# A scan's levels issued in two halves: product and update of each level per batch of 256 tokens, and a new order of the steps

## The chip, the core and the metric

One core of a Trainium2 chip. The metric is the device time of one execution of the kernel, in microseconds (us); a smaller time is better. The engines are TensorE (PE; PEld is its weight load), VectorE (DVE), ScalarE (ACT), GpSimd (POOL) and SyncE (SP), which issues most of the DMAs.

## What is computed

16 sequences of 256 tokens, 128 features, fp32. The block is an attention part, gated linear attention with a decay, and a mixture of 8 experts, 2 for each token. Cut to what matters:

```python
h = layernorm(x) * (1 + ca) + sa
q, k, v = silu(h @ wq), sigmoid(h @ wk), h @ wv
f = 1 - k                                     # the decay; its sign follows from f - 0.5
S_t = S_(t-1) * exp(log f_t) + k_t v_t        # scan over 256 tokens
o_t = scale * q_t S_t
x = x + ga * (normed(o * sigmoid(h @ wg1 @ wg2)) @ wo)

h = layernorm(x) * (1 + cb) + sb
top 2 of softmax(h @ Wg), renormed
y = sum over both of score * (relu(h @ W1[e] + b1[e]) @ W2[e] + b2[e])
x = x + gb * y
```

## The kernel before

The tokens are worked in 8 groups of 512, that is, 2 sequences (called batches b) or 4 tiles of 128 tokens. For each group the scan is done as a tree. `level0` multiplies keys and queries inside each token, and levels 1 to 7 double the length of a block each time: at level i the block is m = 2^(i-1) long. The step `level.n.i` is a product on TensorE: for each of the 4 tiles of group n, keys of the tile times the queries of the second halves of its blocks, into PSUM L0 or L1 in turn (line 812). The step `carry.n.i` is VectorE's update after it: it multiplies the queries of second halves and the keys of first halves by the decay across the block, in one instruction over 512 columns (line 608), and makes the decays of the next level from pairs of this one's (`compound`, line 560). Level 7 has two updates of 128 columns (lines 616, 617). The step `copy.n.i` puts the product under a mask into the attention matrix `at` (line 627; levels 6 and 7 are copied by ScalarE, lines 463 to 468). Level i + 1 needs the update of level i and, for its PSUM, the copy of level i - 1. Behind the levels come `cross` (across the tiles of a batch), `mix` (times the values), `og` (gate), `stats2`, `turn2`, `onT`, `out` (with `wog`, output weights scaled by GpSimd), `x2`, `stats3`, `h2`, `turn3`, `logits`, `choose`, `rank` and `place`, which together give each token its two experts. All of these go through PSUM A0.

The experts run over chunks of groups: [0], [1, 2], [3, 4], [5, 6], [7]. When the last group of a chunk is placed, `table` (VectorE) gives each token its row (row_idx, line 731); then `scatter.n.i` (GpSimd, indirect DMAs, line 409, two for each tile of group n) writes the rows of h2 to DRAM, sorted by expert. A chunk's rows are worked in duos of two tiles: 8, 12, 12, 12, 8 duos, numbered 0 to 51 over the chunks. Of a duo, `load` (SP) reads its rows, `tr` transposes them (TensorE, line 882), `xT` copies (ScalarE), `up` and `relu` are the first product, `down` the second, `evict` copies it (ScalarE, line 501) and `store` (SP) writes it. `wload` (SP) brings the weights of the tiles whose expert is known only from the table (`numbers` reads it into SP's registers). `gather.n.i` (GpSimd, line 419, two for each tile) brings both rows of each token back when every store of the chunk has landed; `part`, `both` and `final` combine them and `outstore` writes them.

The order is written out in the list ORDER: each engine runs its own steps in the order of this list, one behind the other, and waits on semaphores. A step is name.group.index or name.duo. A wait thus holds everything behind it on its engine. Functions at L757 (`mm`) and L761 (`turn`) issue nearly all matmuls, so tiles tell them apart: L are the levels, A the steps through A0, F keys, queries and values, MT, MU and MD the experts' three steps. An fp32 matmul shows as two in the trace: a level's 4 are 8.

In the list before, each level of a group is one step each of level, carry and copy. Around the places that matter here it reads (parts left out):

```
level0.3 vg.3.0 og.2 ... level.3.1 ... carry.3.1 down.1 ... copy.3.1 level.3.2 ... out.2
... down.19 load.25 xT.21 vg.7.0 evict.19 qraw.7 rstd.6.2 store.19 ... level0.7 ... level.7.1
gather.1.0 ... gather.2.0 table.3 ... gather.2.1 ... scatter.5.0 ... scatter.6.3 ... gather.2.2
... rstd.7.1 ... turn2.7 ... wog.7 ... down.29 load.35 xT.31 out.7
```

## Time and profile before

| | |
|---|---|
| median of 3 runs | 373.88 us (373.81 to 374.17) |
| the profiled execution | 375.06 us, of which the span from first to last instruction is 373.0 us |
| mean granted TensorE clock | 0.870 of full |
| busy, share of the span | TensorE 79%, its weight load 71%, VectorE 55%, ScalarE 41%, GpSimd 47% |
| HBM | 35.44 MB read, 15.96 MB written |

Busy shares are means over stages with different limits. The slices of the page show TensorE's load over the time, and its granted clock (a 9 is 90% or more, of a mean between the two levels of 1.2 and 2.4 GHz). A line of the timeline gives the start, the time, the engine, the line of the kernel, the operation, out<-in with the shape, and how many instructions are merged; in square brackets is how long the engine had been idle and what ended that.

### The profile page before, as it was taken

The page shows a single profiled execution, that of the slowest core. Times are in us where ns is not written, and L with a number is a line of the kernel's source. Part 1 is how long each engine was busy: PE and PEld are TensorE (multiplying, and loading weights), DVE is VectorE, ACT ScalarE, POOL GpSimd, SP SyncE. Part 2 cuts the span into 40 slices and gives each one's busy share as a digit, 9 for nine tenths or more (in the row PEclk, how much of TensorE's full clock was granted, in tenths as well). Part 3 has the DMA queues.
Part 4 walks back from the last instruction along what each step waited for, and adds up shares of the span by engine and source line. Part 5 has one row for each costly group of instructions (what it writes and reads, how often), then busy time and mean ns, then how long its engine had stood idle before and what let it go on. Part 6 is the DMA issues. An engine that isn't in the chain of part 4 may idle for free.

```text
span 373.0 us, 6924 instructions
## 1 busy us (share of the span) xinstructions
PE 295.9 (79%) x2101; PEld 266.2 (71%) x2101; DVE 205.1 (55%) x812; ACT 152.2 (41%) x472; POOL 173.6 (47%) x214
## 2 busy tenths in 40 slices
PE   4678759967999978998899599997986978798400
PEld 1365758666899877678789499997986977788400
DVE  2586397678389777657978445685224432020222
ACT  1323101401635730344364337654663665475411
POOL 4410031372023188781108861377776577417771
PEclk9978585865899998599899969999998999899955
DMA  5399200012225013144421924184954799748531
GB/s 142 119 397 385 118 28 0 17 63 81 84 67 170 18 56 93 46 109 137 112 80 35 330 99 122 57 224 132 318 171 128 192 302 293 191 130 267 127 77 42
DMA packets 52259, 51.84 MB, mean 139 GB/s; under 512 B 5552, under 2 KB 39936, under 8 KB 51712
## 3 DMA queue, kind: packets, MB, share of 16 engines
q1 hardware_dynamic: 47984, 42.63, 36.8%
q0 software_dynamic: 4096, 8.40, 7.9%
q10 hardware_dynamic: 144, 0.39, 0.4%
q8 instruction: 17, 0.28, 0.3%
q14 instruction: 18, 0.15, 0.1%
HBM read 35.44 MB, written 15.96 MB: 138 GB/s over the span
## 4 chain that ended last, share of the span: by engine, by line
PE 30%; POOL 21%; issue 17%; DVE 12%; DMA 11%; SPq 4%; ACT 3%; POOLq 0%; ACTq 0%; DVEq 0%
POOL rows_in L409 9%; PE L L757 8%; POOL back L419 8%; PE MD L757 7%; PE MU L757 5%; DMA back<-rows_out,row_idx 4%; PE F L757 4%; PE A L757 3%; DMA rows_out<-ysb 3%; DMA x_sb<-in_L_attn_x_dram 3%; POOL rstd L387 3%; DVE stat L550 2%; DVE qk L608 2%; SPq L328 2%; PE MT L882 1%
## 5 line engine op out<-in xcount | busy, mean ns | idle before, releaser
L409 POOL DMA_INDIRECT rows_in<-h,row_idx x64 | 66.2, 1035 | 57.6 <-DVE row_idx L731 39.7
L757 PE MATMUL L<-qk 128*128 128x64 f32 (+3 forms) x480 | 73.3, 306 | 19.0 <-DVE qk L608 16.8
L757 PEld LDWEIGHTS L<-qk 128*128 128x128 f32 (+2 forms) x480 | 67.5, 220 | 26.7 <-DVE qk L608 20.0
L419 POOL DMA_INDIRECT back<-rows_out,row_idx x64 | 62.3, 973 | 36.2 <-issue 32.6
L385 POOL TENSOR_TENSOR var_eps<-mean_var,eps 128x4 f32<-128x4 f32 x24 | 6.3, 263 | 94.2 <-DVE mean_var L555 94.1
L608 DVE TENSOR_TENSOR qk<-qk,decay 128x512 f32<-128x512 f32 x48 | 33.9, 706 | 22.4 <-PE L L757 22.2
L495 ACT ACTIVATE hid<-MU,wbuf 128x128 f32<-128x128 f32 x118 | 33.9, 368 | 29.2 <-PE MU L757 29.0
L757 PE MATMUL MD<-wbuf,hid 128*128 128x128 f32 x236 | 38.5, 287 | 4.7 <-ACT ysb L501 4.7
L741 DVE SCALAR_TENSOR_TENSOR both<-back,score,part 128x128 f32<-128x128 f32 x32 | 9.1, 346 | 58.3 <-ACT part L506 58.3
L757 PE MATMUL MU<-xT,wbuf 128*128 128x128 f32 x236 | 34.3, 288 | 7.0 <-issue 4.7
L757 PEld LDWEIGHTS MD<-wbuf,hid 128*128 128x128 f32 x236 | 32.9, 202 | 5.9 <-issue 5.9
L757 PEld LDWEIGHTS MU<-xT,wbuf 128*128 128x128 f32 x236 | 30.2, 198 | 9.1 <-issue 5.3
L501 ACT ACTIVATE ysb<-MD 128x256 f32<-128x256 f32 (+1 forms) x52 | 19.5, 374 | 40.8 <-PE MD L757 30.3
L495 ACT ACTIVATE hid<-MU,w_own 128x128 f32<-128x128 f32 x80 | 22.8, 369 | 15.8 <-PE MU L757 15.8
L488 ACT ACTIVATE xT<-MT 128x256 f32<-128x256 f32 (+1 forms) x52 | 19.8, 382 | 17.9 <-PE MT L882 17.8
L757 PE MATMUL MD<-w_own,hid 128*128 128x128 f32 x160 | 25.8, 285 | 1.3 <-ACT hid L495 1.2
L387 POOL TENSOR_TENSOR rstd<-var_eps,minus_half 128x4 f32<-128x4 f32 x24 | 25.6, 1067 | 1.9
L757 PE MATMUL MU<-xT,w_own 128*128 128x128 f32 x160 | 22.6, 286 | 1.9 <-ACT xT L488 1.1
L757 PE MATMUL MD<-ident,wbuf 128*128 128x128 f32 x118 | 23.4, 280 | 0.0
L757 PEld LDWEIGHTS MD<-w_own,hid 128*128 128x128 f32 x160 | 21.9, 199 | 1.9 <-ACT hid L495 1.9
L757 PEld LDWEIGHTS MU<-xT,w_own 128*128 128x128 f32 x160 | 20.4, 198 | 4.0 <-issue 2.3
L627 DVE COPY_PREDICATED at<-level_mask,L 128x256 f32<-128x256 int32 x40 | 21.7, 543 | 0.0
(140 smaller groups left out, 520.6 us busy)
## 6 DMA issues: line engine op xcount, KB each, us to landing
wbuf<-in_L_ffn_packed_dram SPq DMA_DIRECT2D x59, 257.5 KB, 3.5
xs<-rows_in SPq DMA_DIRECT2D x47, 128.0 KB, 2.7
rows_out<-ysb SPq DMA_DIRECT2D x47, 128.0 KB
rows_in<-zeros SPq DMA_DIRECT2D x8, 384.0 KB, 12.2
w_own<-in_L_ffn_packed_dram SPq DMA_DIRECT2D x1, 2060.0 KB, 17.0
x_sb<-in_L_attn_x_dram SPq DMA_DIRECT2D x8, 256.0 KB, 3.2
out_dram<-res SPq DMA_DIRECT2D x8, 256.0 KB, 2.7
ga_t<-mod_rows_dram SPq DMA_DIRECT2D x1, 1024.0 KB, 4.6
```

Of the source, the lines that this page charges most:

```text
L328: _, experts[n] = nc.values_load_multi_w_load_instructions(table[0:1, n, 0:TILES[n] - E], engines=(mybir.EngineType.SP,), min_val=0, max_v ...
L387: pool.tensor_tensor(rstd[:, i], var_eps[:, i], minus_half[:], ALU.pow).then_inc(rstd_ready[i], 1)
L409: pool.indirect_dma_start(out=rows_in[chunk % 2], out_offset=bass.IndirectOffsetOnAxis(ap=row_idx[:, n, i, k:k + 1], axis=0), in_=h2[:, n ...
L419: pool.indirect_dma_start(out=back[:, n % 2, i, k], out_offset=None, in_=rows_out[chunk], in_offset=bass.IndirectOffsetOnAxis(ap=row_idx[: ...
L488: act.activation(xT[:, p, 0:size(n) * P], MT[:, 0:size(n) * P], ACT.Copy).then_inc(xT_ready, 1)
L495: last = act.activation(hid[:, p, k, j], MU[:, o:o + P], ACT.Relu, bias=weights(n, k)[:, B1_AT + j:B1_AT + j + 1])
L501: act.activation(ysb[:, p, 0:size(n)], MD[:, 0:size(n) * P].rearrange("p (k d) -> p k d", k=size(n)), ACT.Copy).then_inc(evicted, 1)
L550: last = dve.bn_stats(stat[:, i, t], src[:, t])
L608: dve.tensor_tensor(part_view, part_view, over_two.unsqueeze(3).to_broadcast([D, 2, blocks, m]), ALU.mult).then_inc(carried[i + 1], 1)
L627: dve.copy_predicated(dst, msk, src).then_inc(level_copied[i], 1)
L741: last = dve.scalar_tensor_tensor(both[:, t], back[:, p, t, 1], score[:, n, 1, t:t + 1], part[:, t], ALU.mult, ALU.add)
L757: return pe.matmul(o, lhsT, rhs, start=start, stop=stop)
```

## The change

Each level's product and update become two steps, one for each batch. The index of `level` and `carry` is now 2 * level + batch: level.3.5 is level 2 of group 3, batch 1. The product of a batch covers two tiles, and the update of a batch 256 columns; the decays' `compound` follows the update of batch 1. The semaphores `carried` and `level_ps` count batches. The masked copies still take both batches at once and wait for both. Level 0, cross and mix are as they were.

The order list is a new one. Steps of a group's chain stand further ahead of the experts' steps than before: level0.7 stands when down.16 has been issued on TensorE (before: down.19), cross.7 behind down.22 (before: down.26), cross.3 behind down.3 (before: down.4), and table.3 behind down.20 (before: down.21). On GpSimd, gather.2.0 and gather.2.1 have gone from ahead of scatter.5.0 to behind scatter.6.3, rstd.7.1 and wog.7, scatter.7 goes ahead of gather.4.0, and some rstd and wog have traded places with one scatter. On SP, xload.4, 5 and 6 stand a step or two earlier, numbers.1 earlier, numbers.2 behind wload.15, numbers.3 ahead of wload.25 and wload.26, and numbers.4 ahead of wload.39.

The new list around the same places (parts left out):

```
... carry.3.2 rstd.2.2 carry.3.3 load.7 level.3.4 copy.3.1 xT.3 level.3.5 up.3 carry.3.4 carry.3.5 copy.3.2
level0.7 vg.7.0 og.6 tr.19 vgc.7.0 level.7.2 ... level.7.3 ... vg.7.1 ... level.7.7 ... tr.21 down.19 carry.7.7
gather.1.0 ... table.3 gather.1.2 ... gather.1.3 ... scatter.5.0 ... scatter.6.3 ... rstd.7.1 ... down.28
store.27 relu.29 wog.7 gather.2.0 out.7 load.32 ... up.30
```

The diff without the list:

```diff
@@ -280,10 +291,11 @@
 
         SCATTERED = [16 * NT * TOP * sum(len(g) for g in CHUNKS[n % 2:n + 1:2]) for n in range(len(CHUNKS))]
 
-        def halves(p, m, first_q, first_k, blocks):
+        def halves(p, b, m, blocks):
+
             base = qk[p][:]
-            return bass.AP(tensor=base.tensor, offset=first_q,
-                           ap=[list(base.ap[0]), [GROUP + first_k - first_q, 2], [2 * m, blocks], [1, m]])
+            return bass.AP(tensor=base.tensor, offset=b * T + m,
+                           ap=[list(base.ap[0]), [GROUP - m, 2], [2 * m, blocks], [1, m]])
 
         block = ctx.enter_context(nc.Block())
 
@@ -443,7 +455,7 @@
                 elif step == "kf":
                     act.wait_ge(k_ps, n + 1)
                     wait(act, cross_ps, n - 1)
-                    wait(act, carried[1], n - 1)
+                    wait(act, carried[1], NB * (n - 1))
                     act.activation(qk[p][:, 1], F1[:], ACT.Sigmoid)
                     act.activation(f[:, p], F1[:], ACT.Sigmoid, scale=-1.0).then_inc(f_ready, 1)
                 elif step == "qsig":
@@ -457,13 +469,13 @@
                     act.activation(gate[:, p, 2 * i:2 * i + 2], vg[:, :, D:2 * D], ACT.Sigmoid)
                     act.activation(v[:, p, 2 * i:2 * i + 2], vg[:, :, 0:D], ACT.Copy).then_inc(vg_copied[i], 1)
                 elif step == "copy6":
-                    act.wait_ge(level_ps[6], n + 1)
+                    act.wait_ge(level_ps[6], NB * (n + 1))
                     act.wait_ge(level_copied[5], n + 1)
                     ps = LEVEL_PS[6].rearrange("p (c t) -> p c t", c=NT)
                     act.activation(at[0:32, p, :, 32:64], ps[0:32, :, 0:32], ACT.Copy)
                     act.activation(at[64:96, p, :, 96:128], ps[64:96, :, 32:64], ACT.Copy).then_inc(level_copied[6], 1)
                 elif step == "copy7":
-                    act.wait_ge(level_ps[7], n + 1)
+                    act.wait_ge(level_ps[7], NB * (n + 1))
                     ps = LEVEL_PS[7].rearrange("p (c t) -> p c t", c=NT)
                     act.activation(at[0:64, p, :, 64:128], ps[0:64], ACT.Copy).then_inc(level_copied[7], 1)
                 elif step == "ct":
@@ -588,7 +600,7 @@
                     dve.wait_ge(a_ready, n + 1)
                     wait(dve, cross_ps, n - 1)
                     compound(p, 0)
-                    dve.tensor_tensor(qk[p][:, 0], qraw[:, p], decay[p][0][:], ALU.mult).then_inc(carried[1], 1)
+                    dve.tensor_tensor(qk[p][:, 0], qraw[:, p], decay[p][0][:], ALU.mult).then_inc(carried[1], NB)
                 elif step == "copy0":
                     if n == 0:
                         dve.wait_ge(setup_pool, POOL_SETUP["masks"])
@@ -597,28 +609,27 @@
                     dve.tensor_tensor(at[:, p], L0[:].rearrange("p (c t) -> p c t", c=NT),
                                       ident[:].unsqueeze(1).to_broadcast([P, NT, P]), ALU.mult).then_inc(level_copied[0], 1)
                 elif step == "carry":
-                    m = 1 << (i - 1)
-                    dve.wait_ge(level_ps[i], n + 1)
-                    dve.wait_ge(carried[i], n + 1)
-                    wait(dve, compounded, (LEVELS - 2) * n + min(i - 1, LEVELS - 2))
-                    if i < LEVELS:
-                        blocks = GROUP // (2 * m)
-                        part_view = halves(p, m, m, 0, blocks)
-                        over_two = decay[p][i - 1][:].rearrange("p (b two) -> p two b", two=2)
+                    level, b = divmod(i, NB)
+                    m = 1 << (level - 1)
+                    dve.wait_ge(level_ps[level], NB * n + b + 1)
+                    dve.wait_ge(carried[level], NB * n + b + 1)
+                    wait(dve, compounded, (LEVELS - 2) * n + min(level - 1, LEVELS - 2))
+                    if level < LEVELS:
+                        blocks = T // (2 * m)
+                        part_view = halves(p, b, m, blocks)
+                        over_two = decay[p][level - 1][:, b * T // m:(b + 1) * T // m].rearrange("p (b two) -> p two b", two=2)
                         dve.tensor_tensor(part_view, part_view, over_two.unsqueeze(3).to_broadcast([D, 2, blocks, m]),
-                                          ALU.mult).then_inc(carried[i + 1], 1)
-                        if i < LEVELS - 1:
-                            compound(p, i).then_inc(compounded, 1)
+                                          ALU.mult).then_inc(carried[level + 1], 1)
+                        if level < LEVELS - 1 and b == NB - 1:
+                            compound(p, level).then_inc(compounded, 1)
                     else:
-                        over_four = decay[p][i - 1][:].rearrange("p (b four) -> p b four", four=4)
-                        q2 = qk[p][:, 0].rearrange("p (b c m) -> p b c m", b=NB, c=4)[:, :, 3]
-                        k1 = qk[p][:, 1].rearrange("p (b c m) -> p b c m", b=NB, c=4)[:, :, 0]
-                        dve.tensor_tensor(q2, q2, over_four[:, :, 2:3].to_broadcast([D, NB, m]), ALU.mult)
-                        dve.tensor_tensor(k1, k1, over_four[:, :, 1:2].to_broadcast([D, NB, m]),
-                                          ALU.mult).then_inc(carried[8], 1)
+                        over_four = decay[p][level - 1][:, 4 * b:4 * b + 4]
+                        q2, k1 = qk[p][:, 0, b * T + 3 * m:b * T + 4 * m], qk[p][:, 1, b * T:b * T + m]
+                        dve.tensor_tensor(q2, q2, over_four[:, 2:3].to_broadcast([D, m]), ALU.mult)
+                        dve.tensor_tensor(k1, k1, over_four[:, 1:2].to_broadcast([D, m]), ALU.mult).then_inc(carried[8], 1)
                 elif step == "copy":
                     m = 1 << (i - 1)
-                    dve.wait_ge(level_ps[i], n + 1)
+                    dve.wait_ge(level_ps[i], NB * (n + 1))
                     dve.wait_ge(level_copied[i - 1], n + 1)
                     dst = at[:, p].rearrange("p c (b two m) -> p c b two m", two=2, m=m)[:, :, :, 1]
                     src = LEVEL_PS[i].rearrange("p (c b m) -> p c b m", c=NT, m=m)
@@ -810,21 +821,22 @@
                         last = mm(L0[:, tok], qk[p][:, 1, tok], qraw[:, p, tok])
                     last.then_inc(level_ps[0], 1)
                 elif step == "level":
-                    m = 1 << (i - 1)
-                    pe.wait_ge(carried[i], n + 1)
-                    if i == 1:
+                    level, b = divmod(i, NB)
+                    m = 1 << (level - 1)
+                    pe.wait_ge(carried[level], NB * n + b + 1)
+                    if level == 1:
                         wait(pe, level_copied[7], n)
                     else:
-                        pe.wait_ge(level_copied[i - 2], n + 1)
-                    rows = {6: 96, 7: 64}.get(i, P)
-                    for t in range(NT):
+                        pe.wait_ge(level_copied[level - 2], n + 1)
+                    rows = {6: 96, 7: 64}.get(level, P)
+                    for t in range(b * TB, (b + 1) * TB):
                         tok = slice(t * P, (t + 1) * P)
                         q_second = qk[p][:, 0, tok].rearrange("p (b two m) -> p b two m", two=2, m=m)[:, :, 1]
-                        last = mm(LEVEL_PS[i][0:rows, t * P // 2:(t + 1) * P // 2].rearrange("p (b m) -> p b m", m=m),
+                        last = mm(LEVEL_PS[level][0:rows, t * P // 2:(t + 1) * P // 2].rearrange("p (b m) -> p b m", m=m),
                                   qk[p][:, 1, t * P:t * P + rows], q_second)
-                    last.then_inc(level_ps[i], 1)
+                    last.then_inc(level_ps[level], 1)
                 elif step == "cross":
-                    pe.wait_ge(carried[8], n + 1)
+                    pe.wait_ge(carried[8], NB * (n + 1))
                     pe.wait_ge(level_copied[6], n + 1)
                     for b in range(NB):
                         s, t = slice(2 * b * P, (2 * b + 1) * P), slice((2 * b + 1) * P, (2 * b + 2) * P)
```

## Rows read from the trace of the kernel before

**Rows 1.** The page's part 1, the whole execution: engine, busy us, share of the span, instructions.

```profile
PE 295.9 (79%) x2101; PEld 266.2 (71%) x2101; DVE 205.1 (55%) x812; ACT 152.2 (41%) x472; POOL 173.6 (47%) x214
```

**Rows 2.** Stretches: us, busy us (instructions) of PE, PEld, DVE, ACT, POOL, granted clock, DMA share, GB/s.

```profile
20.00:130.00 110.00, 93.48 (x587) 81.39 (x586) 80.03 (x318) 35.52 (x102) 25.04 (x32) 0.78 0.33 116
130.00:168.00 38.00, 32.15 (x203) 28.05 (x201) 25.53 (x101) 11.76 (x34) 30.90 (x33) 0.82 0.26 75
168.00:253.00 85.00, 77.50 (x622) 73.38 (x622) 58.73 (x248) 41.14 (x130) 36.46 (x42) 0.94 0.46 134
253.00:331.00 78.00, 64.12 (x519) 60.79 (x518) 24.55 (x97) 43.62 (x149) 49.64 (x52) 0.96 0.70 207
```

**Rows 3.** The chain of waits, in order of time: start us, us, what.

```profile
128.91 0.74 POOL rows_in L409
...
167.40 0.72 POOL wog L399
```

**Rows 4.** Waits of GpSimd, whole execution: who waited for whom, us in total, times, longest.

```profile
POOL rows_in L409 <- DVE row_idx L731: 39.7, 3, 16.9
```

**Rows 5.** Timeline of TensorE at levels 6, 7 of group 0 and level 4 of group 1.

```profile
36.55 1.02 PE L757 MATMUL L<-qk 128*96 128x64 f32 x8 [1.66 <-DVE qk L608]
38.35 1.12 PE L757 MATMUL L<-qk 128*64 128x64 f32 x8 [0.79 <-DVE qk L608]
...
55.30 1.97 PE L757 MATMUL L<-qk 128*128 128x64 f32 x8 [3.70 <-DVE qk L608]
```

**Rows 6.** Waits of VectorE from 20 to 130 us.

```profile
DVE qk L608 <- PE L L757: 13.0, 14, 2.6
...
DVE qk L616 <- PE L L757: 1.6, 2, 1.2
```

**Rows 7.** VectorE's groups by shape, whole execution: count, busy us, mean ns, idle us before.

```profile
L608 DVE TENSOR_TENSOR qk<-qk,decay 128x512 f32<-128x512 f32 x48 | 33.9, 706 | 22.4 <-PE L L757 22.2
...
L560 DVE TENSOR_TENSOR decay<-decay 128x256 f32<-128x256 f32 x8 | 3.4, 429 | 0.8
...
L616 DVE TENSOR_TENSOR qk<-qk,decay 128x128 f32<-128x128 f32 x8 | 2.3, 292 | 6.3 <-PE L L757 6.3
```

**Rows 8.** Timeline of VectorE, 74.9 to 76 us.

```profile
74.97 0.45 DVE L560 TENSOR_TENSOR decay<-decay 128x256 f32<-128x256 f32 x1
75.34 0.72 DVE L591 TENSOR_TENSOR qk<-qraw,decay 128x512 f32<-128x512 f32 x1
75.98 0.68 DVE L597 TENSOR_TENSOR at<-L,ident 128x512 f32<-128x512 f32 x1
```

**Rows 9.** Timeline of TensorE at the first duo of chunk 1.

```profile
164.90 0.38 PE L882 MATMUL MT<-ident,xs 128*128 128x128 f32 x2
```

**Rows 10.** Timeline of TensorE at the start of group 7's levels, and at out.7.

```profile
238.17 1.03 PE L757 MATMUL F<-w_in,hT 128*128 128x256 f32 x4
...
240.06 1.16 PE L757 MATMUL L<-qraw,qk 128*128 128x128 f32 x8
...
242.62 1.00 PE L757 MATMUL L<-qk 128*128 128x64 f32 x8
...
282.58 1.73 PE L757 MATMUL A<-wog,onT 128*128 128x128 f32 x8 [4.43 <-POOL wog L399]
```

**Rows 11.** Timeline of GpSimd, 241 to 355 us.

```profile
241.42 1.09 POOL L419 DMA_INDIRECT back<-rows_out,row_idx  x1 [1.87 <-DMA rows_out<-ysb]
...
252.05 0.95 POOL L419 DMA_INDIRECT back<-rows_out,row_idx  x1 [0.30 <-issue]
...
257.06 1.00 POOL L409 DMA_INDIRECT rows_in<-h,row_idx  x1 [0.30 <-issue]
...
281.72 0.71 POOL L399 TENSOR_TENSOR wog<-won_c,ga_t 128x256 f32<-128x256 f32 x1
...
333.90 0.95 POOL L419 DMA_INDIRECT back<-rows_out,row_idx  x1 [11.29 <-issue]
...
354.88 0.95 POOL L419 DMA_INDIRECT back<-rows_out,row_idx  x1 [0.94 <-issue]
```

More of the change, by code:

```diff
@@ L59 @@
-relu.13 level.6.2 wog.5 scatter.3.1 down.12 xT.14 carry.6.2 wload.15 copy.6.2 store.11 out.5 evict.12 wload.16
-scatter.3.2 level.6.3 x2.5 store.12 load.17 up.14 load.18 stats3.5 xload.7 tr.15 scatter.3.3 relu.14 down.13 load.19
-xT.15 up.15 evict.13 wload.17 carry.6.3 rstd.5.2 copy.6.3 tr.16 store.13 relu.15 level.6.4 stats1.7 scatter.4.0
-down.14 xT.16 carry.6.4 h2.5 level.6.5 evict.14 wload.18 scatter.4.1 copy.6.4 up.16 store.14 carry.6.5 turn3.5
-copy.6.5 relu.16 level.6.6 scatter.4.2 h2T.5 tr.17 carry.6.6 down.15 copy6.6 xT.17 scatter.4.3 logits.5 evict.15
@@ L69 @@
-copy0.7 level.7.1 evict.20 wload.24 turn3.6 carry.7.1 store.20 gather.1.1 up.22 h2T.6 copy.7.1 tr.23 relu.22 logits.6
-load.27 gather.1.2 down.21 xT.23 choose.6 level.7.2 evict.21 wload.25 gather.1.3 score.6 rank.6 carry.7.2 store.21
-up.23 place.6 tr.24 gather.2.0 table.3 relu.23 down.22 load.28 xT.24 level.7.3 evict.22 wload.26 gather.2.1 copy.7.2
-up.24 part.1 store.22 carry.7.3 numbers.3 tr.25 down.23 relu.24 copy.7.3 scatter.5.0 both.1 xT.25 level.7.4 final.1
-evict.23 up.25 scatter.5.1 carry.7.4 tr.26 relu.25 down.24 copy.7.4 wload.27 xT.26 scatter.5.2 level.7.5 evict.24
@@ new lines @@
+stats2.4 level.5.3 turn2.4 tr.8 copy0.5 onT.4 rstd.4.1 load.12 carry.5.2 xT.8 carry.5.3 part.0 up.8 copy.5.1 wog.4
+level.5.4 relu.8 both.0 level.5.5 out.4 carry.5.4 carry.5.5 tr.9 level.5.6 x2.4 xT.9 load.13 level.5.7 up.9 stats3.4
+xload.6 tr.10 relu.9 down.8 load.14 xT.10 up.10 evict.8 wload.12 copy.5.2 rstd.4.2 carry.5.6 tr.11 store.8 relu.10
+carry.5.7 down.9 load.15 copy.5.3 h2.4 xT.11 level.5.8 evict.9 wload.13 level.5.9 stats1.6 turn3.4 store.9 up.11 h2T.4
+carry.5.8 rstd.6.0 carry.5.9 level.5.10 relu.11 copy.5.4 level.5.11 final.0 logits.4 carry.5.10 tr.12 outstore.0
@@ new lines @@
+down.10 carry.5.11 xT.12 load.16 copy.5.5 choose.4 level.5.12 evict.10 wload.14 level.5.13 up.12 copy6.5 carry.5.12
+store.10 carry.5.13 score.4 level.5.14 norm1.6 relu.12 level.5.15 rank.4 tr.13 carry.5.14 copy7.5 down.11 carry.5.15
+load.17 xT.13 place.4 table.2 cross.5 evict.11 wload.15 turn1.6 ct.5 up.13 hT.6 store.11 mix.5 relu.13 scatter.3.0
+numbers.2 keys.6 og.5 stats2.5 queries.6 kf.6 scatter.3.1 turn2.5 qsig.6 tr.14 vg.6.0 onT.5 qraw.6 rstd.5.1 xT.14
+down.12 load.18 decays.6 vgc.6.0 wog.5 level0.6 evict.12 wload.16 scatter.3.2 out.5 copy0.6 store.12 level.6.2 x2.5
@@ new lines @@
+down.18 load.24 xT.20 up.20 evict.18 carry.7.5 rstd.6.2 store.18 copy.7.2 level.7.7 relu.20 carry.7.6 tr.21 down.19
+carry.7.7 load.25 h2.6 xT.21 level.7.8 copy.7.3 evict.19 turn3.6 carry.7.8 store.19 level.7.9 h2T.6 level.7.10
+carry.7.9 up.21 copy.7.4 carry.7.10 logits.6 relu.21 gather.1.0 level.7.11 choose.6 level.7.12 tr.22 down.20 xT.22
+load.26 carry.7.11 gather.1.1 score.6 copy.7.5 rank.6 carry.7.12 evict.20 wload.24 level.7.13 place.6 level.7.14
+store.20 copy6.7 up.22 table.3 gather.1.2 tr.23 relu.22 down.21 load.27 gather.1.3 xT.23 carry.7.13 numbers.3 up.23
@@ new lines @@
+gather.3.1 down.33 load.39 xT.35 place.7 outstore.2 up.35 evict.33 table.4 wload.37 gather.3.2 tr.36 relu.35 down.34
+store.33 load.40 xT.36 gather.3.3 up.36 evict.34 wload.38 tr.37 store.34 relu.36 down.35 load.41 scatter.7.0 numbers.4
+xT.37 up.37 evict.35 tr.38 relu.37 down.36 scatter.7.1 xT.38 part.3 up.38 scatter.7.2 tr.39 evict.36 wload.39 both.3
+relu.38 down.37 store.35 final.3 xT.39 wload.40 scatter.7.3 tr.40 xT.40 store.36 tr.41 wload.41 evict.37 load.42
+gather.4.0 up.39 load.43 store.37 down.38 outstore.3 relu.39 gather.4.1 xT.41 load.44 up.40 evict.38 wload.42 down.39
```

123 lines of the change are left out of this document (62 added, 61 removed).

## The prediction

> **What bounds the kernel now.** I read first the busy times of the whole execution: TensorE has 296 of 373 us, VectorE 205, GpSimd 174 [rows 1], so no engine is full from end to end. The table of stretches then divides the time [rows 2]. From 20 to 130 us, with four groups' chains and the first experts, TensorE has 93 of 110 us at a mean granted clock of 0.78 and VectorE 80. From 130 to 168 GpSimd has 31 of 38. From 168 to 253 TensorE has 77.5 of 85 at 0.94, so that is a TensorE stretch. From 253 to 331 the DMA share is highest (0.70), with TensorE at 64 of 78. What comes after 331 is the last experts and the gathers of groups 5, 6 and 7.
>
> The chain of waits says which of these are handed on. At 128.91 it passes from the vector work to the scatters of groups 1 and 2, and it stays on GpSimd until the scaled output weights (wog) of group 4 at 167.40 [rows 3]. The waits of GpSimd show why: its scatters stood 39.7 us in three waits for row_idx, that is, for the table of a chunk [rows 4]. So everything up to 130 us is worth what it moves table.1. Table.1 follows group 2's choice, and that lies in VectorE's and TensorE's queues among the levels of group 3. The levels of groups 0 to 3 are thus the path.
>
> In a level, TensorE multiplies all four tiles (8 matmuls), then VectorE updates 512 columns. Bare, at the high clock, that is 1.80 us from one level's start to the next (36.55 to 38.35), of which the product is 1.02 us; at the low clock (1.2 of the two levels 1.2 and 2.4 GHz) the product is 1.97 us [rows 5]. In 20 to 130 us VectorE waited 14 times for a product of a level ahead of an update, 13.0 us, and twice, 1.6 us, ahead of the last one [rows 6].
>
> **The change, part by part.** The sum is made against the profiled execution: span 373.0 us, time 375.06 us, which is 2.06 us around the span. The median of the runs is 373.88 us, 1.18 us less than the profiled one; differences are carried over to it as they are.
>
> *Half products.* An update of batch 0 may start when two of four tiles are done. Each of the 16 waits of [rows 6] can shrink by half a product: 0.5 us at the high clock, up to 1.0 at the low one [rows 5]. Some waits are shorter than that, some products are at the low clock; I take 16 x 0.51 = 8.2 us gained in groups 0 to 3. Bounds: 14.6 us if all of them go, 4 us if half of them are set by other products that stand ahead in TensorE's queue.
>
> *Half updates.* An update of 512 columns takes 706 ns, a TENSOR_TENSOR of 256 columns 429 ns [rows 7], so two cost 858: 0.15 us more a level. By start-to-start times the 256-column one takes 75.34 - 74.97 = 0.37 and the 512-column one 75.98 - 75.34 = 0.64 [rows 8], two against one 0.10 us more. Level 7 had two of 128 columns at 292 ns [rows 7] and gets four of 64; a straight line through 429 and 292 gives an estimate of 0.22 us each, 0.30 us more. A group costs 6 x 0.10 to 0.15 + 0.30 = 0.9 to 1.2 us; I take 1.08, and 4.3 us for four groups, all of it on the path, as VectorE is some 80 of 110 us busy there.
>
> The row shows a fixed part in each vector instruction: halving 706 ns leaves 429, not 353. The Trainium skill, VectorE: DVE Perf Modes, section "The TRN2 errata — SBUF-src ops pay a fixed extra latency per instruction", states this rule and advises tiles of 512 or more elements, so it speaks against this change; by its formula (N + 151) / 0.96 the halves would take 424 ns and a level cost 0.16 us more, against 0.10 to 0.15 here. The trace agrees.
>
> *Half products' own cost.* No row shows a level's product stopped in the middle. Next to other products a wait costs nothing (0, taken, as both halves normally stand side by side in the queue); from a stop a level takes 1.02 us and inside a full queue 1.00 [rows 5, 10], so the nearest rows give 0.02 us; if a stop empties the engine every time, a matmul's 0.2 us x 56 = 11 us is the far end. It isn't below nothing, since no matmul is removed.
>
> *Chains ahead of experts, early.* Group 3's output product (out.2) stands before down.1 where it stood behind it; at table.1 the last product down issued is down.3, not down.4. Of experts' work that stood ahead of levels, some 1 us (0 to 2) leaves the path. Table.1 comes 8.2 - 4.3 + 1.0 = 4.9 us earlier.
>
> *130 to 168.* Between table.1 (128.91) and wog.4 (167.40) GpSimd does the same 16 scatters, 8 gathers and reciprocal roots [rows 3]; only single roots are moved by one scatter. These 38.5 us stay, and tr.8, at 164.90 [rows 9], with them. A faster chain 4 waits here for wog.4. Nothing more is won or lost; the 4.9 us pass through.
>
> *168 to 253.* TensorE is short of full by 7.5 us [rows 2]; its work is the same. I take 0.5 us of gain (0 to 3). The load of x for group 7 keeps its place behind store.12 on SP. On SP, numbers.3 is moved ahead of wload.25 and wload.26, which then wait for table.3; the duos 22 to 24 on TensorE cover that.
>
> *GpSimd at 241 to 282.* gather.2.0 and gather.2.1 go behind scatter.6. They lie between 252.05 and 257.06 [rows 11], so the scatters of groups 5 and 6 could begin 5.0 us earlier. But gather.1 waits for the store of duo 19, at 241.42 [rows 11], and in the new order group 7's level 0, its two products vg and three levels stand ahead of down.19 on TensorE, which were behind it: 1.16 + 2 x 1.03 + 3 x 1.00 = 6.2 us [rows 10]. gather.1 then begins at 247.6 and, 10.6 us long (241.42 to 252.05), ends at 258.3. scatter.5 starts there and not at 257.06: 1.2 us later. Bounds: 5.0 us earlier (duo 19 not late), 3 us later.
>
> *253 to 331.* wog.7 stood behind gather.2.2, and out.7 held TensorE for 4.43 us until it had come [rows 10, 11]. Now wog.7 follows scatter.6.3 at once, about 2.3 us sooner, but TensorE also meets out.7 a duo earlier. Duos 29 to 31 are left over to fill the time until chunk 3's rows are loaded. I take 2.0 us gained (0 to 4.4). Then 12 duos of chunk 3 and 8 of chunk 4, as before; the gathers of groups 5 and 6 follow chunk 3's last store from 333.90 on and reach to those of group 7 at 354.88 nearly without a gap [rows 11]. That tail is the same 39 us.
>
> The sum: -8.2 + 4.3 - 1.0 - 0.5 + 1.2 - 2.0 = -6.2 us. Profiled 375.06 - 6.2 = 368.9 us; median 373.88 - 6.2 = 367.7 us. With each term within its bounds, and not all at one end, this case gives 362 to 372 us.
>
> **The rivals.**
>
> *Duo 19's store is late (slower).* Place: down.19, behind four levels of group 7. If TensorE takes those levels at the chain's pace, 1.80 us instead of 1.00 [rows 5], three of them cost 2.4 us more, and scatter.5 comes 3.6 us later, not 1.2. Chunk 3 and the tail follow. If then the waits on products shrink by only 4 us, the half updates (4.3 us) eat that, and out.7's wait stays: 373.88 + 3.6 + 0.3 = 377.8 us. It decides from the point at which the store lands more than 5.0 us later than table.1's gain has brought it forward. For it: GpSimd has no gap between 241.42 and 282 [rows 11]. Against it: TensorE can do experts between the halves.
>
> *VectorE is the bound (no change).* In the levels VectorE does update, compound and copy in one queue. If its other work already fills the products' shadow, the change is carried out without doing what it says, TensorE waiting for it as before: 4.3 us gained, 4.3 spent, the rest -0.5 + 1.2 - 1.0: 373.6 us. For it: the 80 us of VectorE in 110 [rows 2]. Against it: the 14.6 us of waits.
>
> *The clock comes back too (much faster).* Shorter stops of TensorE between half products keep the granted clock at 2.4 GHz more of the time. At 0.78 over 110 us [rows 2], 24 us of product time are lost; a third of that is 8 us more: 359.7 us. The Trainium skill, TensorE: Matmul & The Clock Gate, section "What's actually happening", says that the throttled state is the default and that activity releases it, which is the mechanism of this rival. Against it: the work per microsecond hardly changes while VectorE limits it.
>
> **How the numbers follow.** The forecast has a chance of 0.48, late duo 19 of 0.25, VectorE's bound of 0.13, the clock of 0.14. The predicted time is 367.7 us. The low end takes in most of the clock's case and the high end most of the late store's: 360.5 to 377.5 us. A measurement of this kernel can tell about 0.2%, 0.75 us, from no change: faster (below 373.1) 0.48 + 0.14 = 0.62; same 0.13; slower (above 374.6) 0.25.
>
> **What would show it.** After, VectorE's waits for products of levels in the first 130 us should be some 8 us shorter, and its updates 96 of about 430 ns in place of 48. row_idx of table.1 should lie near 124 us and wog.4 some 38 us behind it; if that distance is kept while table.1 hasn't moved, VectorE was the bound. The first gather of group 1 should start near 242 (247.6 - 4.9 - 0.5) and the first scatter of group 5 near 253; later than 257 means the late store. TensorE's wait ahead of out.7 should be below 4.4 us. The prediction is wrong if the granted clock in the first 130 us is much above or below 0.78, if the wait for the load of x moves to another group, or if table.3 rather than gather.1 lets scatter.5 go.

## The result and the profile after

The changed kernel takes 359.6 us (median of 4, 357.2 to 360.6), against 373.85 us before; the ratio is 0.9616 (95% interval 0.9562 to 0.9669), that is 14.3 us less (14.4 by the ratio). 367.7 us had been forecast, with a low end of 360.5. The direction was right, and the gain forecast, 6.2 us, was less than half of what came. A second set of runs of the changed kernel on another chip gave a ratio of 0.9650 (0.9601 to 0.9699).

The page's part 1, and below it the table of stretches of the changed kernel, with the columns of [rows 1] and [rows 2]:

```profile
PE 286.2 (80%) x2101; PEld 257.0 (72%) x2101; DVE 207.5 (58%) x876; ACT 152.8 (43%) x472; POOL 171.4 (48%) x214
```

```profile
20.00:130.00 110.00, 94.67 (x641) 83.64 (x641) 89.11 (x374) 38.05 (x107) 32.94 (x41) 0.84 0.35 119
130.00:168.00 38.00, 33.51 (x227) 29.27 (x225) 27.61 (x122) 14.79 (x45) 23.29 (x27) 0.82 0.32 91
168.00:253.00 85.00, 77.74 (x641) 73.04 (x641) 58.90 (x263) 43.27 (x136) 43.01 (x48) 0.97 0.48 138
253.00:331.00 78.00, 66.46 (x553) 62.66 (x552) 16.17 (x70) 47.82 (x165) 51.16 (x55) 0.99 0.81 238
```

Up to 130 us TensorE now does 641 instructions where it did 587, in about the same time (94.7 and 93.5 us), and VectorE 374 where it did 318; of these 56 more, 32 are only the halves of groups 0 to 3. In all VectorE is busy 207.5 us, 2.4 us more than before, while TensorE's busy time fell by 9.7 us with the same 2101 matmuls. That goes with the higher mean granted clock, 0.895 against 0.870.

What VectorE waited for from 20 to 130 us, the answer to [rows 6]:

```profile
DVE qk L621 <- PE L L768: 4.5, 7, 1.9
...
DVE qk L628 <- PE L L768: 2.0, 3, 1.6
```

14.6 us of waits in 16 places have become 6.5 us in 10. (The same 110 us hold some 10 us more of later work than before.) And GpSimd's timeline, the answer to [rows 3] and [rows 11]:

```profile
118.45 1.05 POOL L421 DMA_INDIRECT rows_in<-h,row_idx  x1 [7.62 <-DVE row_idx L742]
...
157.67 0.72 POOL L411 TENSOR_TENSOR wog<-won_c,ga_t 128x256 f32<-128x256 f32 x1
...
230.71 1.05 POOL L431 DMA_INDIRECT back<-rows_out,row_idx  x1 [4.47 <-DMA rows_out<-ysb]
...
239.68 0.95 POOL L431 DMA_INDIRECT back<-rows_out,row_idx  x1 [0.30 <-issue]
240.94 1.00 POOL L421 DMA_INDIRECT rows_in<-h,row_idx  x1 [0.30 <-issue]
...
262.42 0.72 POOL L411 TENSOR_TENSOR wog<-won_c,ga_t 128x256 f32<-128x256 f32 x1
...
317.46 0.95 POOL L431 DMA_INDIRECT back<-rows_out,row_idx  x1 [10.87 <-issue]
...
338.08 0.95 POOL L431 DMA_INDIRECT back<-rows_out,row_idx  x1 [0.69 <-issue]
```

Held against before, the first scatter of chunk 1 starts 10.5 us earlier (118.45, was 128.91), wog.4 9.7 us earlier, gather.1 10.7 us, scatter.5 16.1 us (240.94, was 257.06), wog.7 19.3 us, gather.5 16.4 us and gather.7 16.8 us. So in these two executions the gain arises in two places, ahead of table.1 and between gather.1 and scatter.5; in between and behind it is handed on. The two spans differ by 16.8 us, the medians by 14.3: the profiled execution of before was a long one for its kernel, and how far single points can be trusted is said below.

### The profile page after: what moved, and what is told of

It reads as the page before. It is cut to its first block and busy times, and to the rows that moved or that the text cites. A ratio compares the mean times of both kernels' runs of the same rounds, so it can differ in the third digit from the quotient of the medians.

```text
span 356.2 us, 7099 instructions
## 1 busy us (share of the span) xinstructions
PE 286.2 (80%) x2101; PEld 257.0 (72%) x2101; DVE 207.5 (58%) x876; ACT 152.8 (43%) x472; POOL 171.4 (48%) x214
## 5 line engine op out<-in xcount | busy, mean ns | idle before, releaser
L421 POOL DMA_INDIRECT rows_in<-h,row_idx x64 | 65.3, 1020 | 46.0 <-DVE row_idx L742 28.1
L768 PE MATMUL L<-qk 128*128 128x64 f32 (+3 forms) x480 | 69.3, 291 | 11.0 <-DVE qk L621 10.7
L768 PEld LDWEIGHTS L<-qk 128*128 128x128 f32 (+2 forms) x480 | 64.1, 207 | 18.9 <-DVE qk L621 13.1
L621 DVE TENSOR_TENSOR qk<-qk,decay 128x256 f32<-128x256 f32 x96 | 38.0, 421 | 7.7 <-PE L L768 7.1
L768 PE MATMUL MD<-wbuf,hid 128*128 128x128 f32 x236 | 37.7, 284 | 3.1 <-ACT ysb L513 2.9
L513 ACT ACTIVATE ysb<-MD 128x256 f32<-128x256 f32 (+1 forms) x52 | 19.3, 372 | 34.0 <-PE MD L768 16.9
L500 ACT ACTIVATE xT<-MT 128x256 f32<-128x256 f32 (+1 forms) x52 | 19.6, 378 | 20.7 <-PE MT L894 20.6
L768 PE MATMUL MD<-w_own,hid 128*128 128x128 f32 x160 | 24.5, 276 | 0.0
L768 PE MATMUL F<-hT,w_in 128*128 128x512 f32 x32 | 22.8, 821 | 0.8 <-ACT hT L451 0.8
L651 DVE SCALAR_TENSOR_TENSOR x<-A,rstd,x_sb 128x128 f32<-128x128 f32 x32 | 9.0, 343 | 24.6 <-PE A L768 24.6
## 6 DMA issues: line engine op xcount, KB each, us to landing
w_own<-in_L_ffn_packed_dram SPq DMA_DIRECT2D x1, 2060.0 KB, 16.8
```

The lines of the kernel that those rows point to most:

```text
L421: pool.indirect_dma_start(out=rows_in[chunk % 2], out_offset=bass.IndirectOffsetOnAxis(ap=row_idx[:, n, i, k:k + 1], axis=0), in_=h2[:, n ...
L500: act.activation(xT[:, p, 0:size(n) * P], MT[:, 0:size(n) * P], ACT.Copy).then_inc(xT_ready, 1)
L513: act.activation(ysb[:, p, 0:size(n)], MD[:, 0:size(n) * P].rearrange("p (k d) -> p k d", k=size(n)), ACT.Copy).then_inc(evicted, 1)
L621: dve.tensor_tensor(part_view, part_view, over_two.unsqueeze(3).to_broadcast([D, 2, blocks, m]), ALU.mult).then_inc(carried[level + 1], 1)
L651: last = dve.scalar_tensor_tensor(x2[:, n, t], A0[:, t * D:(t + 1) * D], rstd[:, 1, t:t + 1], x_sb[:, p, t], ALU.mult, ALU.add)
L768: return pe.matmul(o, lhsT, rhs, start=start, stop=stop)
```

## The experiments

Each ratio is to runs of the kernel before on the same chip. A gain in us is (1 - ratio) x 373.85. The changed kernel's is 14.4 us by its ratio and 14.3 by the medians; 14.3 is used. The intervals are wide against many of the differences below: 0.01 of a ratio is 3.7 us.

| kernel | median us | ratio (95% interval) | gain us |
|---|---|---|---|
| half_updates_only | 371.3 | 0.9956 (0.9915 to 0.9997) | 1.6 |
| split_old_order | 364.1 | 0.9732 (0.9635 to 0.9828) | 10.0 |
| overlap_g0_3_old_order | 363.5 | 0.9784 (0.9721 to 0.9848) | 8.1 |
| overlap_g4_7_old_order | 370.4 | 0.9957 (0.9920 to 0.9994) | 1.6 |
| whole_new_order | 362.3 | 0.9695 (0.9611 to 0.9779) | 11.4 |
| new_order_to_table0 | 369.8 | 0.9883 (0.9836 to 0.9930) | 4.4 |
| new_order_to_table1 | 366.3 | 0.9808 (0.9752 to 0.9865) | 7.2 |
| new_order_from_table1 | 368.2 | 0.9883 (0.9839 to 0.9927) | 4.4 |
| halves_no_overlap | 390.9 | 1.0432 (1.0323 to 1.0541) | -16.2 |
| gather2_back | 363.2 | 0.9730 (0.9654 to 0.9807) | 10.1 |
| before_filled | 372.4 | 0.9950 (0.9892 to 1.0009) | 1.9 |
| after_filled | 358.9 | 0.9598 (0.9438 to 0.9757) | 15.0 |
| gather1_late | 367.5 | 0.9827 (0.9692 to 0.9962) | 6.5 |
| duo19_earlier | 360.8 | 0.9671 (0.9615 to 0.9727) | 12.3 |
| changed_again | 359.5 | 0.9650 (0.9601 to 0.9699) | 13.1 |

### The halves: their price and their overlap

**half_updates_only**, in the kernel before:

```diff
-part_view = halves(p, m, m, 0, blocks)
-dve.tensor_tensor(part_view, part_view, ..., ALU.mult).then_inc(carried[i + 1], 1)
+for b in range(NB):
+    part_view = halves(p, m, b * T + m, b * T, blocks)
+    last = dve.tensor_tensor(part_view, part_view, ..., ALU.mult)
+last.then_inc(carried[i + 1], 1)
```

> The kernel before, but each update of a level is two instructions of 256 columns, one for each batch (level 7: four of 64 columns), back to back, with one semaphore step behind the last; products and order are unchanged. It measures the price of the pieces alone. My sum had 0.9 to 1.2 us a group, 4.3 us for groups 0 to 3 on the path and nothing behind: 378 us. If the pieces hide in VectorE's idle time, 374 to 375 us. VectorE's updates: 96 of about 430 ns.

It wasn't slower; it was, if anything, a little faster. VectorE at levels 6 and 7 of group 0, first in the kernel before, then with half updates:

```profile
37.60 0.69 DVE L608 TENSOR_TENSOR qk<-qk,decay 128x512 f32<-128x512 f32 x1 [0.68 <-PE L L757]
39.50 0.29 DVE L616 TENSOR_TENSOR qk<-qk,decay 128x128 f32<-128x128 f32 x1 [1.21 <-PE L L757]
39.71 0.29 DVE L617 TENSOR_TENSOR qk<-qk,decay 128x128 f32<-128x128 f32 x1
```

```profile
38.58 0.76 DVE L609 TENSOR_TENSOR qk<-qk,decay 128x256 f32<-128x256 f32 x2 [0.57 <-PE L L759]
40.55 0.23 DVE L618 TENSOR_TENSOR qk<-qk,decay 128x64 f32<-128x64 f32 x1 [1.21 <-PE L L759]
...
40.97 0.22 DVE L619 TENSOR_TENSOR qk<-qk,decay 128x64 f32<-128x64 f32 x1
```

Two updates of 256 columns take 0.76 us together, not 2 x 0.43: the second starts before the first has ended. That is 0.07 us over the 0.69 of one. The last level's four take 0.64 us (40.55 to 41.19) where two took 0.50. A group pays 6 x 0.07 + 0.14 = 0.56 us, and VectorE's busy time over all 8 groups is near it: 208.6 us against 205.1, 0.44 a group. I had taken 1.08.

**split_old_order** puts the code of the change into the old list:

```diff
-level.3.1 ... carry.3.1
+level.3.2 level.3.3 ... carry.3.2 carry.3.3
```

> The code of the change (half products, half updates) in the order list of before: each level and each carry is replaced in its place by its two halves, one behind the other. If overlap inside a level gave the time (my sum: 8.2 us won, 4.3 us paid), this gives 370 us by the sum and about 363 if overlap was worth more than I took. If the new order gave it, 373 us or more. The granted clock from 20 to 130 us should stay near 0.78 if order is what raised it.

10.0 us gained, 8.4 of them (4.5 to 12.4) over the half updates alone: the overlap's worth, with whatever the half products cost themselves taken off. Where it lies was told apart by letting only some groups overlap:

```diff
-pe.wait_ge(carried[level], NB * n + b + 1)
+pe.wait_ge(carried[level], NB * (n + 1) if n >= 4 else NB * n + b + 1)
...
-dve.wait_ge(level_ps[level], NB * n + b + 1)
+dve.wait_ge(level_ps[level], NB * (n + 1) if n >= 4 else NB * n + b + 1)
```

> Half products and half updates in the old order; only in groups 0 to 3 may one batch be multiplied while the other is updated, in groups 4 to 7 each half waits for both. My sum laid all of the overlap's gain here: then it is as fast as with overlap in all groups, 364 us. If the later half gave as much, 367 to 368 us.

> The same with the overlap in groups 4 to 7 alone. By my sum (TensorE is full from 168 to 253 us, nothing to win there) 371 us, as the half updates alone; if the waits that the levels of groups 5 and 6 still had are worth the 5 to 6 us that the trace of the halves in the old order shows there, 365 to 368 us.

Overlap in groups 0 to 3 alone gives 8.1 us, the same within the intervals as in all groups; in groups 4 to 7 alone it gives 1.6 us, the same as the half updates without it (the difference is 0.0, give or take 2.1). So the overlap's gain lies where the sum had it. Its worth is put at 8.1 - 1.6 = 6.5 us (3.7 to 9.2) by one pair of runs and at 10.0 - 1.6 = 8.4 by the other.

The traces show something of the later overlap all the same. From wog.4 to wog.6 it is 60.0 us in split_old_order and 60.4 in overlap_g4_7_old_order, the two old-order kernels whose later groups overlap. It is 62.4 in overlap_g0_3_old_order, 63.4 in half_updates_only and 65.6 in the trace of before. So of the 5.6 us that split_old_order gains there on before, some 2 to 3 go with the overlap and the rest with a trace of before that is long there. No gain from it can be told at the end.

**halves_no_overlap** has the new list, and each half waits for both of the stage before, in all groups.

> The changed kernel with its order and its half instructions, but each half product waits for both updates of the level before and each half update for both products, so that no batch is multiplied while the other is updated. The difference to the changed kernel (359.6 us) is what overlap is worth in this order, the pieces being paid in both. By my sum, 8.2 us in groups 0 to 3 and little later: 368 us. If overlap was worth more than I took, 372 us or more; if order was the source, 361 us.

It lies far above all three figures: 31 us slower than the changed kernel. In the new list the two halves of a level stand apart, with steps of experts and of other groups between them. With waits for both, each level is held from the first half's place to the second's. This run therefore does not price the overlap. It shows that this list can be used only with it, or with whole steps at the place of the second half, as the next one.

### The order

**whole_new_order**: the code of before with the new list, in which every pair of halves is one whole step again. For group 3, level 1:

```diff
-level.3.2 ... level.3.3 ... carry.3.2 ... carry.3.3
+level.3.1 (where level.3.3 stood) ... carry.3.1 (where carry.3.3 stood)
```

> The code of before (whole products and updates) in the new order list, each level and carry at the place of its second half. If the order gave the time, 361 to 364 us; if overlap did, 370 us or more, and 378 if a chain put ahead of the experts without overlap only blocks them behind it.

The order alone gives 11.4 us (8.3 to 14.5) where the halves alone gave 10.0 (6.4 to 13.6). In two by two, in us gained:

| | old order | new order |
|---|---|---|
| whole | 0 | 11.4 |
| halves | 10.0 | 14.3 |

Each is worth 10 to 11 us by itself and 3 to 4 us beside the other, and these last two differ from nothing only barely or not at all (4.3, give or take 4.1, and 2.9, give or take 3.7). The part that doesn't add is 11.4 + 10.0 - 14.3 = 7.1 us (1.9 to 12.3). VectorE's waits for level products from 20 to 130 us, first with halves in the old order, then with whole steps in the new one:

```profile
DVE qk L621 <- PE L L768: 8.3, 8, 3.4
...
DVE qk L628 <- PE L L768: 0.2, 1, 0.2
```

```profile
DVE qk L608 <- PE L L757: 9.6, 13, 1.6
...
DVE qk L616 <- PE L L757: 1.4, 3, 0.8
```

From 14.6 us before to 8.5 and to 11.0, and to 6.5 with both: 6.1 and 3.6 us less alone, 8.1 together. So these waits hold only a small part of what doesn't add. Where it lies shows in the start of the first scatter of chunk 1, which waits for table.1. Each number is one execution of a kernel without fillers:

| list up to table.1, steps | first scatter of chunk 1, us |
|---|---|
| old, no overlap in groups 0 to 3 | 128.06, 128.91, 129.16, 129.38 |
| old, halves that overlap | 121.17, 124.08 |
| new, whole steps | 121.46, 123.42 |
| new, halves that overlap | 118.45, 121.23, 121.27, 122.66, 122.81 |

For example half_updates_only, split_old_order and whole_new_order:

```profile
128.06 1.05 POOL L409 DMA_INDIRECT rows_in<-h,row_idx  x1 [10.28 <-DVE row_idx L733]
```

```profile
124.08 1.05 POOL L421 DMA_INDIRECT rows_in<-h,row_idx  x1 [10.61 <-DVE row_idx L742]
```

```profile
121.46 1.05 POOL L409 DMA_INDIRECT rows_in<-h,row_idx  x1 [8.01 <-DVE row_idx L731]
```

Either change alone brings table.1 forward by some 5 to 8 us, and both together by hardly more: the middle of the last row is 121.3. So ahead of table.1 the two fill the same time. What the order still adds beside the halves comes behind it.

The list was then cut at table.0 and at table.1. The steps that the old list has up to there stand in the new list's order, the others as before; or the reverse.

> Whole products and updates. The steps that stood in the old list up to table.0 (groups 0 and 1, part of 2; no expert runs yet) stand in the new list's order, the rest in the old one's. With the whole new order table.0 came 5.1 us earlier. If that part of the gain has nothing to do with experts, but with the next group's norm, keys and queries being spread between the levels, it comes here too and is handed on to the end: 368 to 369 us. If only experts matter, 373.5 us.

> Whole products and updates, new order for all that stood up to table.1 (groups 0 to 3, duos 0 to 4), old order behind it. If the front part gives it, table.1 is 7.4 us early as in the whole new order, and GpSimd's stretch and what follows pass it on: 366 us. If the old order behind it can't use it, more.

> Whole products and updates, old order up to table.1, new order behind it. The whole new order won 11.2 us, of which 7.4 stood at table.1 already. If the parts add, this gives 3.8 us, of them 5.0 from the two gather steps put behind scatter.6: 369.7 us. If the late part needs the early one, 373 us.

The parts are 7.2 and 4.4 us, 11.6 together against the whole's 11.4, as expected. What I hadn't expected when I made the sum is the first row: 4.4 us are won up to table.0, when no expert has run. TensorE shows a place where it could arise, in group 0, before and with whole steps in the new order:

```profile
26.42 1.81 PE L757 MATMUL L<-qk 128*128 128x64 f32 x8
28.03 3.09 PE L757 MATMUL F<-hT,w_in 128*128 128x512 f32 x4
30.95 1.00 PE L757 MATMUL L<-qk 128*128 128x64 f32 x8
```

```profile
30.73 1.97 PE L757 MATMUL L<-qk 128*128 128x64 f32 x8
32.50 2.02 PE L757 MATMUL F<-hT,w_in 128*128 128x512 f32 x2
34.31 1.07 PE L757 MATMUL L<-qk 128*96 128x64 f32 x8
35.21 1.08 PE L757 MATMUL F<-hT,w_in 128*128 128x512 f32 x2
36.22 0.68 PE L757 MATMUL L<-qk 128*64 128x64 f32 x8
```

Before, both products of the next group, keys and queries, stood between levels 3 and 4, 3.09 us in one piece, longer than any update takes. In the new order the work of keys and queries stands in pieces of 1 to 2 us between the last levels, where TensorE waited for updates before (1.66 and 0.79 us at levels 6 and 7 [rows 5]). Group 0's last update ends at 37.43 us there and at 40.00 before. No run moves these products alone, so their share of the 4.4 us isn't shown, and what gives the 2.8 us from table.0 to table.1 is open.

### GpSimd between 230 and 262 us

**gather2_back**, in the changed kernel's list:

```diff
-... gather.1.3 ... scatter.5.0 ... wog.7 gather.2.0 ... gather.2.1
+... gather.1.3 ... gather.2.0 gather.2.1 scatter.5.0 ... wog.7
```

> The changed kernel with gather.2.0 and gather.2.1 put back ahead of scatter.5.0 on GpSimd's queue. scatter.5.0 starts 5.0 us later, at about 246. If GpSimd sets when chunk 3 can start, as my sum had it, the end is 5 us later: 364.6 us. If TensorE has duos 25 to 31 to do in any case, less than 2 us later: 360 to 361 us.

```profile
232.32 1.05 POOL L431 DMA_INDIRECT back<-rows_out,row_idx  x1 [4.47 <-DMA rows_out<-ysb]
...
246.30 0.95 POOL L431 DMA_INDIRECT back<-rows_out,row_idx  x1 [0.30 <-issue]
247.56 1.00 POOL L421 DMA_INDIRECT rows_in<-h,row_idx  x1 [0.30 <-issue]
```

From gather.1's start to scatter.5's it is 15.2 us here and 10.2 in the changed kernel (240.94 - 230.71): the 5.0 us that were read from [rows 11]. Of them 14.3 - 10.1 = 4.2 us (0.7 to 7.7) arrive at the end. That is as much as the new order gives behind table.1 with whole steps (4.4 us), and with the two steps put back the kernel is no faster than the halves in the old order (10.1 against 10.0). So by the medians the place of these two gather steps accounts for what the new order adds beside the halves; the intervals leave room for a few us more or less.

**gather1_late** puts the gather of group 1 behind wog.7, with its part, both, final and store moved to match.

> The changed kernel with the gather of group 1 behind scatter.6 (with part.1, both.1, final.1 and its store moved behind gather.2). scatter.5.0 then waits for table.3 alone, 238.2 instead of 240.9. If GpSimd's queue is what starts chunk 3, the end is 2.7 us earlier: 357 us. If the displaced gather crowds the later ones, or TensorE is the bound there, 359.6 us or more.

scatter.5 did start at 239.44, on table.3. But it was 7.8 us slower than the changed kernel (2.4 to 13.2). rstd.7.2 had stayed in its place behind gather.2, and now stood behind 14 gathers instead of 6: it was ready only at 280.90. GpSimd's row, and TensorE's wait for the h2 of group 7 that it scales:

```profile
279.86 1.04 POOL L399 TENSOR_TENSOR rstd<-var_eps,minus_half 128x4 f32<-128x4 f32 x1
```

```profile
PE A L772 <- DVE h L670: 9.8, 1, 9.8
```

The experiment says nothing on what 2.7 us at scatter.5 are worth. It shows what a small step behind a queue of gathers costs.

**duo19_earlier** moves levels 2 and 3 of group 7 behind down.19; **changed_again** is the changed kernel beside it.

> The changed kernel with levels 2 and 3 of group 7 (four half products, three updates, one copy) behind down.19 and not ahead of it. The store of duo 19 should land 2 to 3 us earlier and with it gather.1, so that scatter.5 waits for table.3 (238.2) alone: 1 to 2.5 us faster than the changed kernel beside it. If group 7's chain is what the end hangs on, slower by as much.

> The changed kernel itself, on the same chip as the three others, to compare them with: 359.6 us.

By the ratios it was 0.8 us slower, give or take 2.8: no difference is shown, and the 1 to 2.5 us faster that were expected are not there. Its profile, of the longest of its six executions, says why little can come of it:

```profile
242.51 1.00 POOL L421 DMA_INDIRECT rows_in<-h,row_idx  x1 [1.49 <-DVE row_idx L742]
```

gather.1 started at 231.00, 1.4 us earlier than in changed_again (232.43). But then GpSimd waited 1.49 us for table.3, and scatter.5 started at 242.51 where it was 242.67. With the store earlier, the table is the next limit.

### The clock

**before_filled** and **after_filled** put two matmuls that nothing reads ahead of a level's product, where TensorE waits:

```diff
+if n < 2 and i > 1:
+    for _ in range(2):
+        mm(MD[:, 0:P], ident[:], ident[:])
 pe.wait_ge(carried[i], n + 1)
```

> The kernel before with two more matmuls (identity times identity, into PSUM MD, which nothing reads then) ahead of each product of levels 2 to 7 in groups 0 and 1, in the place where TensorE waits for the update. It tells what the granted clock costs: if the low clock from 40 to 70 us (0.61 to 0.71) is on the path, it rises and table.0 comes 2 to 4 us earlier, 370 to 372 us; if it isn't, the extra 0.5 us a level only adds, up to 5 us: 374 to 378 us.

> The same filler ahead of the product of batch 0 in levels 2 to 7 of groups 0 and 1 of the changed kernel. The waits are shorter here, so the filler itself costs more: 359 to 363 us if the clock pays for it, 363 to 366 us if not.

The stretch from 40 to 70 us, before and before_filled:

```profile
40.00:70.00 30.00, 24.36 (x123) 20.62 (x124) 20.01 (x89) 5.45 (x14) 4.58 (x7) 0.65 0.04 11
```

```profile
40.00:70.00 30.00, 25.79 (x177) 22.74 (x177) 23.23 (x106) 6.83 (x17) 7.71 (x10) 0.89 0.05 15
```

The granted clock went from 0.65 to 0.89 of full (1.2 and 2.4 GHz are its levels). In that execution, one of the three fastest of ten, VectorE did 23.2 us of work in 30 instead of 20.0, and the first scatter of chunk 1 started at 124.49, some 4 us early. At the end the ten executions gained 1.9 us with an interval that reaches zero (-0.3 to 4.0), and in the changed kernel 0.7 us, give or take 6.2. The runs as wholes settle more: before_filled had a mean granted clock of 0.891 over a whole execution and changed_again one of 0.890, and they stand at 372.4 and 359.5 us. The same clock comes with 13 us of difference, so a higher clock is not by itself where the 14.3 us come from. What it is worth within the changed kernel isn't shown; only groups 0 and 1 were filled.

## Why the prediction was wrong

The account, forecast against runs, in us (minus is faster):

| term | forecast | measured |
|---|---|---|
| overlap, groups 0 to 3 | -8.2 | -6.5 or -8.4 |
| overlap, later | 0 | 0.0 (-2.1 to 2.1) |
| half updates | +4.3 | -1.6 (-3.2 to -0.1) |
| new order beside the halves | -2.3 | -4.3 (-8.4 to -0.2) |
| sum | -6.2 | -14.3 |

The measured column gives 14.3 with the 8.4, as it must, since its terms are differences of the same runs; it is no second proof of the sum. Of the 8.1 us that the forecast lacked, the half updates' term is 5.9 and the order's 2.0.

**Right.** The half products' term, in size and place. That updates would be 96 of about 430 ns (they are 421), and that VectorE's waits for products would shrink by some 8 us (8.1, of which the halves alone give 6.1). That GpSimd's stretch from table.1 to wog.4 keeps its length: 38.5 us before, 157.67 - 118.45 = 39.2 after, and 38.4 in changed_again. That gather.1, and not table.3, lets scatter.5 go: it starts 0.3 us after the last of gather.1 has ended. That the two gather steps are worth 5.0 us at scatter.5. That the tail keeps its form: gather.5 to gather.7 is 21.0 us before and 20.6 after.

**Wrong, first: the price of half updates, +4.3.** The step was "I take 1.08, and 4.3 us for four groups, all of it on the path". By the rows it is 0.56 a group, 2.2 us in four. The start-to-start time of 0.37 that I read from [rows 8] was one pair, of two different forms; two halves of an update start 0.34 apart (0.76 - 0.42). And four updates of 64 columns take 0.14 us more than two of 128, not 0.30. Above all, the step "all of it on the path" failed: 378 us had been expected of half_updates_only, and it was not slower at the end at all. overlap_g4_7_old_order, which has the half updates too, gained the same 1.6 us. Why it was even faster is open. wog.0, the first scaled output weights, come 1.2 us later in its trace than before (49.31, 48.13), and at table.1 it is 0.9 us ahead (128.06, 128.91). That VectorE, busy for 80 of 110 us, is idle where the price falls would fit, but no run shows it.

The Trainium skill, VectorE: DVE Perf Modes, section "The TRN2 errata — SBUF-src ops pay a fixed extra latency per instruction", says that many small tiles each pay the fixed cost, and advises 512 elements or more. On a single instruction the trace agrees, 421 ns for half of 706. For a pair behind each other it doesn't: two took 0.76 us against 0.69 for one, 0.07 us more and not the 0.16 of that section's formula, and the measurement decides.

**Wrong, second: the order up to table.1.** I looked only at experts' products moved off the path ("Of experts' work ... some 1 us leaves the path") and gave the order 1.0 us there. Alone it is worth 7.2 us up to table.1, 4.4 of them ahead of any expert. Beside the halves little of that is left, since both bring table.1 to about the same place; so this error is one of mechanism more than of the sum.

**Wrong, third: duo 19's store, +6.2 against -5.0.** I let 6.2 us of products put ahead of down.19 set gather.1 back in full, which would have eaten all of the gather steps' 5.0. gather.1 started at 230.71, not at 242. Against the old order with whole steps no set-back shows: from wog.4 to gather.1 it is 74.0 us in the trace of before and 70.9 to 73.6 in the five other kernels with the old list behind table.1 and no overlap there, and 71.5 and 73.3 with whole steps in the new order. Against the halves in the old order there is one, of about half the size. split_old_order:

```profile
162.45 0.72 POOL L411 TENSOR_TENSOR wog<-won_c,ga_t 128x256 f32<-128x256 f32 x1
...
230.91 1.09 POOL L431 DMA_INDIRECT back<-rows_out,row_idx  x1 [1.87 <-DMA rows_out<-ysb]
```

It is 68.5 us there and 68.8 in overlap_g4_7_old_order. In the four traces with the new list, halves and levels 2 and 3 of group 7 ahead of down.19 it is 71.2 to 73.0, and in duo19_earlier, with these levels behind it, 69.8. So the new order gives back 2.4 to 4.6 us that the overlap of the later groups wins in the old one, and scatter.5 still comes earlier, as the gather steps are worth 5.0. These are single traces; what of it reaches the end they can't say.

**Out.7.** The stall of 4.43 us is gone, and nothing can be seen to be won by it: 2.0 us had been taken. From scatter.6's end to gather.5 it is the same time as before within 0.3 us; chunk 3 has to wait for its rows either way. Whether the 2.0 are hidden in another term no run tells.

**One execution as the measure.** The profile of before was of an execution of 375.06 us, while the runs of that kernel on the other chips reached from 370.0 to 378.7. How far a point of a trace can be trusted shows in changed_again, the same program as the changed kernel. Its first scatter of chunk 1, and its stretch up to 130 us:

```profile
122.81 1.05 POOL L421 DMA_INDIRECT rows_in<-h,row_idx  x1 [7.62 <-DVE row_idx L742]
```

```profile
20.00:130.00 110.00, 96.49 (x614) 86.03 (x612) 86.93 (x368) 36.45 (x102) 29.01 (x37) 0.78 0.33 116
```

It is 4.4 us later there than the changed kernel's profile, at a clock of 0.78 in place of 0.84, and yet its span is 356.7 us against 356.2. So "the 4.9 us pass through" held only roughly: of 4.4 us at table.1, 1.7 were left at scatter.5 (242.67) and 0.5 in the span. The profile of the changed kernel is the earliest of the five without fillers that share its list up to table.1 (118.45 to 122.81); they lie near the 124 us that were forecast, and the 10.5 us of gain read there at first is nearer to 8. The 10.7 us at gather.1 are likewise the difference of two single executions.

**The rivals.** The late store did not come as a loss (gather.1 started at 230.71, 10.7 us earlier than before, and scatter.5 well ahead of 257). VectorE as the bound did not either: its waits fell as they should. The clock's case gave the right time, 359.7, and that was luck as far as the runs tell: before_filled had the clock and not the time, and the clock's rise from 0.78 to 0.84 up to 130 us isn't there in changed_again, whose time is the same. The forecast's low end of 360.5 was said to take in most of that case; its own sum of 359.7 lay below it.

## What to carry to other kernels

Price a split of an instruction by two of its halves standing behind each other in a trace, not by adding single durations, and ask whether the engine has idle time for it; here adding gave 4.3 us, pairs in a trace give 2.2, and at the end none of it arrived. In a list of steps, look for the places where a long piece of another chain's work stands between a product and the update that waits for it: spreading it and splitting the product may win the same time, so measure both alone and together: here 11.4 and 10.0 gave 14.3. Put long queues of gathers behind the scatters that a later stage waits for, but keep the small steps that feed the chain ahead of them. And compare points inside traces only over several executions: here one list gave 118 to 123 us at the same step.

## What the runs showed of the hardware

Two fp32 vector updates of 256 columns behind each other took 0.76 us where one of 512 took 0.69; each alone shows as 0.42. Four of 64 columns took 0.64 us, 0.22 each alone. And of the same program two executions can stand 4.4 us apart a third of the way in, with granted clocks of 0.84 and 0.78, and end 0.5 us apart.
